# Adapter products over 64 rows each, two units at once on the row halves of TensorE

## The edit

`lora_h16` is compact: 128 tokens per group instead of 256 with a zero half, so the split into high and low parts takes one instruction per two groups on each engine instead of two. The second products are over 64 rows by 128 tokens. Units are handled in pairs: in the first pass (`lora_own`) unit m0 takes the upper row half and m1 the lower one, alternating; in the second pass (`lora_other`) the halves are exchanged. Each pass waits for a semaphore where it needs one. The order of TensorE's work changes: unit (2,1) gets its adapter products together with (3,1), around the transposes of the last two blocks of W2. On ScalarE `a2_high` moves ahead of the eviction of (2,1), on VectorE `x2_low(6)` moves behind the adapter weights' low parts. The early memset covers the high part only.

```diff
@@ -126,7 +126,7 @@
         lb16 = sb("lb16", [P, 2, NGA, T], F16)
         xt16 = sb("xt16", [P, 2, KC, NTOK], F16)
         lora_h = sb("lora_h", [P, NGA, P])
-        lora_h16 = sb("lora_h16", [P, 2, NGA, TA], F16)
+        lora_h16 = sb("lora_h16", [P, 2, NGA, P], F16)
         x2t16 = sb("x2t16", [P, 2, KC, NH, NB], F16)
         toep = sb("toep", [P, NH, 2, T], F16)
         zeros16 = sb("zeros16", [2 * NH, P], F16)
@@ -334,6 +334,7 @@
         half_mask_ready = sem("half_mask_ready")
         lh_hi = sem("lh_hi")
         lh_ready = sem("lh_ready")
+        lora_half = sem("lora_half")
         decay_ready = sem("decay_ready")
         mag_ready = sem("mag_ready")
         angle_ready = sem("angle_ready")
@@ -551,10 +552,7 @@
             def lora_high(i):
                 J = slice(2 * i, 2 * i + 2)
                 await_read(act, ("la", i))
-                for q in range(2):
-                    rows = slice(q * N, (q + 1) * N)
-                    ins = nc.scalar.activation(lora_h16[rows, 0, J, q * P:(q + 1) * P], lora_h[rows, J, :], ACT.Copy)
-                ins.then_inc(lh_hi, 1)
+                nc.scalar.activation(lora_h16[:, 0, J, :], lora_h[:, J, :], ACT.Copy).then_inc(lh_hi, 1)
 
             for i in range(NGA // 2):
                 lora_high(i)
@@ -596,7 +594,6 @@
                     w2t_high(0)
                     w2t_high(1)
                     wide_trig()
-                if (m, n) == (2, 1):
                     a2_high()
             w2t_high(2)
             w2t_high(3)
@@ -695,7 +692,7 @@
                 V.tensor_tensor(diag, diag, ident[:, :].unsqueeze(1).to_broadcast([P, KC, P]), ALU.add).then_inc(ready, 1)
 
             V.memset(half_pi[:, :], math.pi / 2)
-            V.memset(lora_h16[:, :, :, :], 0.0).then_inc(lora_zeroed, 1)
+            V.memset(lora_h16[:, 0, :, :], 0.0).then_inc(lora_zeroed, 1)
             V.memset(w0_diag[:, :, :], 0.0).then_inc(w0_zeroed, 1)
             dve.wait_ge(lane_ready, 1)
             V.tensor_scalar(lane_mod[:, 0:1], lane[:, :], NH - 1, None, ALU.bitwise_and)
@@ -837,11 +834,7 @@
             def lora_low(i):
                 dve.wait_ge(lh_hi, i + 1)
                 J = slice(2 * i, 2 * i + 2)
-                for q in range(2):
-                    rows, own = slice(q * N, (q + 1) * N), slice(q * P, (q + 1) * P)
-                    ins = V.tensor_tensor(lora_h16[rows, 1, J, own], lora_h[rows, J, :], lora_h16[rows, 0, J, own],
-                                          ALU.subtract)
-                ins.then_inc(lh_ready, 1)
+                V.tensor_tensor(lora_h16[:, 1, J, :], lora_h[:, J, :], lora_h16[:, 0, J, :], ALU.subtract).then_inc(lh_ready, 1)
 
             def both(v):
                 return v.unsqueeze(1).to_broadcast([NH, 2, N])
@@ -898,7 +891,6 @@
 
             w2t_low(0)
             w2t_low(1)
-            x2_low(6)
             await_unit(dve, ("z", 1))
             V.tensor_copy(zt[:, 2:4, :].rearrange("p a h -> p (a h)"), ps(("z", 1))[:, 0:2 * NH]).then_inc(free_of(("z", 1)), 1)
             dve.wait_ge(a2_hi, 1)
@@ -907,6 +899,7 @@
             dve.wait_ge(a2_hi, 2)
             V.scalar_tensor_tensor(awt[:, 1, :, P:AW], ps(("wrt", 0))[:, 0:KC * E].rearrange("p (k n) -> p k n", k=KC), WS,
                                    awt[:, 0, :, P:AW], ALU.mult, ALU.subtract).then_inc(free_of(("wrt", 0)), 1)
+            x2_low(6)
             x2_low(7)
             w2t_low(2)
             w2t_low(3)
@@ -1012,7 +1005,7 @@
 
             pe.wait_ge(lora_zeroed, 1)
             for _ in range(WARM):
-                mm(bank[0][:, :], lora_h16[:, 0, 0, 0:P], lora_h16[:, 0, 0:2, :].rearrange("p j n -> p (j n)"),
+                mm(bank[0][:, :], lora_h16[:, 0, 0, :], lora_h16[:, 0, :, :].rearrange("p j n -> p (j n)"),
                    start=True, stop=True)
 
 
@@ -1065,17 +1058,36 @@
                     product(ps(key)[:, :], [(lambda a: w1t[:, a, k, M], lambda b: xt16[:, b, k, n * HALF:(n + 1) * HALF])],
                             first=(k == 0), final=False)
 
-            def l1_lora(m, n):
-                key = ("l1", (m, n))
-                M = slice(m * P, (m + 1) * P)
-                per = HALF // TA
+            def lora_part(m, n, q, j, p, stop=False):
+
+                a, b = PARTS_USED[p]
+                rows = slice(q * N, (q + 1) * N)
+                c = (j - n * (HALF // TA)) * TA + q * P
+                return mm(ps(("l1", (m, n)))[:, c:c + P], lb16[rows, a, j, m * P:(m + 1) * P], lora_h16[rows, b, j, :],
+                          start=False, stop=stop)
+
+            per = HALF // TA
+
+            def lora_own(m0, m1, n):
+
                 for j in range(n * per, (n + 1) * per):
                     pe.wait_ge(lb_ready, j + 1)
                     pe.wait_ge(lh_ready, j // 2 + 1)
-                    c = (j - n * per) * TA
-                    pairs = [(lambda a: lb16[:, a, j, M], lambda b: lora_h16[:, b, j, :])]
-                    last = product(ps(key)[:, c:c + TA], pairs, first=False, final=(j == (n + 1) * per - 1))
-                last.then_inc(full_of(key), 1)
+                    for p in range(len(PARTS_USED)):
+                        lora_part(m0, n, 0, j, p)
+                        last = lora_part(m1, n, 1, j, p)
+                last.then_inc(lora_half, 1)
+
+            def lora_other(m0, m1, n, done):
+
+                pe.wait_ge(lora_half, done)
+                for j in range(n * per, (n + 1) * per):
+                    for p in range(len(PARTS_USED)):
+                        stop = j == (n + 1) * per - 1 and p == len(PARTS_USED) - 1
+                        last0 = lora_part(m0, n, 1, j, p, stop)
+                        last1 = lora_part(m1, n, 0, j, p, stop)
+                last0.then_inc(full_of(("l1", (m0, n))), 1)
+                last1.then_inc(full_of(("l1", (m1, n))), 1)
 
 
             for g in range(NG0 // 2):
@@ -1103,16 +1115,17 @@
                     last.then_inc(full_of(key), 1)
             l1_main(0, 1)
             l1_main(1, 1)
-            for m in range(KC):
-                l1_lora(m, 0)
-            l1_lora(0, 1)
-            l1_lora(1, 1)
+            lora_own(0, 1, 0)
+            lora_own(2, 3, 0)
+            lora_other(0, 1, 0, 1)
+            lora_own(0, 1, 1)
+            lora_other(2, 3, 0, 2)
 
             pe.wait_ge(eye_added2, 1)
             for k in range(2):
                 transposes(("w2t", k), [w2_nat[:, m, k * P:(k + 1) * P] for m in range(KC)], P)
+            lora_other(0, 1, 1, 3)
             l1_main(2, 1)
-            l1_lora(2, 1)
 
             pe.wait_ge(z_ready, 5)
             transposes(("z", 1), [zcat[:, i].rearrange("h c n -> h (c n)") for i in range(2, 4)], NH, NH)
@@ -1120,9 +1133,10 @@
             transposes(("a2t", 0), [a2_nat[:, k * P:(k + 1) * P] for k in range(KC)], P)
             transposes(("wrt", 0), [wr_nat[:, k * P:(k + 1) * P] for k in range(KC)], E, E)
             l1_main(3, 1)
-            l1_lora(3, 1)
+            lora_own(2, 3, 1)
             for k in range(2, KC):
                 transposes(("w2t", k), [w2_nat[:, m, k * P:(k + 1) * P] for m in range(KC)], P)
+            lora_other(2, 3, 1, 4)
             pe.wait_ge(b2_in, 16 * KC)
             transposes(("b2t", 0), [b2_nat[:, k].rearrange("p e r -> p (e r)") for k in range(KC)], P)
```

## The computation

```python
def _L1_cond_ref(x, adapter_mapping, W, b, lora_As, lora_Bs):
    R = 16; SCALING = 2.0
    base_out = jnp.einsum('bti,oi->bto', x, W) + b
    A = lora_As[adapter_mapping]          # (32, 512, 16)
    Bm = lora_Bs[adapter_mapping]         # (32, 16, 512)
    lora_h = jnp.einsum('bti,bir->btr', x, A)
    lora_out = jnp.einsum('btr,bro->bto', lora_h, Bm)
    return base_out + lora_out * SCALING
x = x + _L1_cond_ref(x, itok_B_0_23, L1_cond_W, L1_cond_b, L1_cond_lora_As, L1_cond_lora_Bs)
```

## Where the time went without the edit

| What | Before |
|---|---|
| median of 3 runs | 117.84 us (117.81 to 117.93) |
| the profiled execution | 118.64 us, its span 116.8 us |
| PE busy | 105.2 us (90%) x1083 |
| DVE busy | 80.8 us (69%) x226 |
| ACT busy | 53.2 us (46%) x94 |
| chain, by engine | PE 44%; DVE 38%; ACT 6%; DMA 4%; issue 4% |
| PE granted clock, 40 slices, in tenths | 9999589999999999999999999999999999999999 |
| memset of `lora_h16` (L698) | 0.912 us, starts at 1.1 us |
| warm-up products (L1015) | 18, first at 2.1 us, last at 7.2 us |
| transposes of the gated rows (L1009, `w_diag`) | 8 in 1.7 us, idle before them 0.6 us, released by DVE w_diag L954 |
| DVE, high-low correction of a unit (L812) | 8 in 5.7 us, 0.737 us each |

### Its profile

How to read it: one execution, slowest core, us unless ns; L and a number is a source line. 1 busy time by engine, 2 the same in 40 slices (tenths; PEclk the granted TensorE clock), 3 DMA queues, 4 the chain that set the end, 5 groups by cost and what they waited for, 6 DMA issues and landing times.

```text
span 116.8 us, 2828 instructions
## 1 busy us (share of the span) xinstructions
PE 105.2 (90%) x1083; PEld 64.0 (55%) x1083; DVE 80.8 (69%) x226; ACT 53.2 (46%) x94; POOL 18.2 (16%) x33
## 2 busy tenths in 40 slices
PE   2964999999999997997999999799999999999940
PEld 0324656654447645955599645354555546666740
DVE  5277889999999989899561599941225242877790
ACT  0031568679990693999099400114423222533200
POOL 6477787281000000000000000000000000000000
PEclk9999589999999999999999999999999999999999
DMA  0199988822399000000000000014999999998483
GB/s 6 50 399 269 299 242 218 254 45 65 88 359 132 6 0 0 3 0 6 0 0 0 6 0 3 0 19 90 283 367 349 348 350 349 348 350 294 136 241 115
DMA packets 23508, 17.77 MB, mean 152 GB/s; under 512 B 11532, under 2 KB 20160, under 8 KB 23496
## 3 DMA queue, kind: packets, MB, share of 16 engines
q1 hardware_dynamic: 22048, 15.85, 45.7%
q0 software_dynamic: 608, 1.20, 3.5%
q10 hardware_dynamic: 840, 0.56, 1.9%
HBM read 15.42 MB, written 2.18 MB: 151 GB/s over the span
## 4 chain that ended last, share of the span: by engine, by line
PE 44%; DVE 38%; ACT 6%; DMA 4%; issue 4%; SPq 0%
PE bank L1054 19%; PE bank L1191 10%; PE bank L1009 10%; PE bank L1029 5%; DMA slot_bc<-in_itok_B_dram 4%; ACT toep L570 3%; DVE x2t L812 2%; DVE toep L670 2%; DVE lb L804 2%; DVE la L799 2%; DVE toep L684 2%; DVE xt L736 2%; DVE ids L778 2%; DVE lora_h L842 1%; DVE arena L986 1%
## 5 line engine op out<-in xcount | busy, mean ns | idle before, releaser
L1054 PE MATMUL bank<-w2t,x2t 128*128 128x512 f16 x96 | 21.9, 379 | 0.0
L1054 PE MATMUL bank<-xt,w1t 128*128 128x512 f16 x96 | 21.4, 379 | 0.0
L1054 PEld LDWEIGHTS bank<-w2t,x2t 128*128 128x128 f16 x96 | 9.2, 98 | 10.8 <-ACT x_sb L621 0.3
L1054 PEld LDWEIGHTS bank<-xt,w1t 128*128 128x128 f16 x96 | 9.2, 98 | 10.5
L976 DVE TENSOR_TENSOR xt<-bank,xt 128x512 f16<-128x512 f32 x8 | 5.5, 691 | 13.3 <-ACT xt L626 13.3
L1191 PE MATMUL bank<-toep,xt 128*32 128x256 f16 (+3 forms) x408 | 14.4, 292 | 0.0
L1191 PEld LDWEIGHTS bank<-toep,xt 128*32 128x32 f16 x408 | 9.6, 97 | 4.7 <-issue 1.2
L626 ACT ACTIVATE xt<-bank 128x512 f16<-128x512 f32 x8 | 4.8, 595 | 11.4 <-PE bank L1009 11.4
L1029 PE MATMUL bank<-x_sb,w_diag 128*128 128x512 f32 x16 | 9.4, 684 | 0.0
L621 ACT ACTIVATE x_sb<-bank 128x512 f32<-128x512 f32 x8 | 4.8, 597 | 8.5 <-PE bank L1054 8.5
L456 POOL DMA_INDIRECT w_blocks<-in_L_cond_weights_dram,w_index x8 | 7.9, 983 | 3.7 <-issue 2.1
(11 more groups left out here) (157 smaller groups left out, 159.6 us busy)
## 6 DMA issues: line engine op xcount, KB each, us to landing
toep<-conv_kernels SPq DMA_DIRECT2D x8, 1024.0 KB, 12.3
arena<-in_L_cond_W_dram SPq DMA_DIRECT2D x2, 1024.0 KB, 6.2
x_sb<-in_x_dram SPq DMA_DIRECT2D x8, 256.0 KB, 3.7
out_dram<-arena SPq DMA_DIRECT2D x22, 64.0 KB, 2.1
arena<-in_L_cond_lora_As_dram SPq DMA_DIRECT2D x32, 32.0 KB, 1.9
out_dram<-arena ACTq DMA_DIRECT2D x6, 64.0 KB, 2.1
x_sb<-in_L_cond_A_dram SPq DMA_DIRECT2D x1, 256.0 KB
x_sb<-in_L_cond_B_dram SPq DMA_DIRECT2D x4, 64.0 KB, 5.2
```

Source lines behind the costliest of these rows:

```text
L1054: last = mm(dst, lhs(a), rhs(b), start=first and i == 0, stop=final and i == n - 1)
```

## Expected

VectorE first, then ScalarE were taken to bound the kernel. Earlier z, then TensorE work, put the last eviction 0.13 us later; a second eviction added 0.65 to 0.69, so about 0.8 us later overall: 118.6 us, range 117.8 to 119.4.

## On the chip

Run time went up by 1.6%.

| | Before | After |
|---|---|---|
| median of the executions | 117.89 us (117.81 to 118.08, 6) | 120.09 us (119.03 to 121.84, 6) |
| profiled execution, its span | 118.64 us, 116.8 us | 120.55 us, 118.8 us |
| instruction fetches on q8 | 8 | 9 |
| z transposes start | 53.97 us | 52.77 us |
| evictions of (2,1) and (3,1) | 54.08 and 58.56 us | 58.61 us, both |

The changed kernel is slower: the ratio is 1.016, with a 95% interval of 1.0098 to 1.0222. It also scatters more, over 2.8 us where the six executions of the kernel before lay within 0.3 us; only the profiled one took 118.64 us. The ratios here leave out executions more than 1.5% above the fastest of the same kernel (here the one of 121.84 us, without which the median is 119.62 us), the medians leave out none.

The account below looks back on a forecast made before the run.

Parts of the forecast that it names:

- the mechanism in the middle: Between z and the gates: z starts earlier, but ScalarE then has two evictions, so exponentials end about 0.8 us later.
- the step that ended the sum at the gates: Behind the exponentials: VectorE, the gates and the last stage move with them, about 0.8 us later; nothing further added.
- halving the VectorE subtractions brings z 0.87 us earlier: VectorE ahead of z: two of four subtractions (1.74 us for four) go, so z starts at 53.10 instead of 53.97.
- The correction that frees the bank for z: VectorE ahead of z: the third second-half correction frees the bank for the z transposes, starting at 53.97 after 0.69 us waiting.
- half-row products overlap like the column halves: TensorE adapter: twelve half-size products at 0.033 us each, 0.39 us a unit against 0.68; without overlap 0.5 us more, 119.1.
- the last eviction would start at 58.69 us and find two units: ScalarE at the layer's end: start 0.13 us later than 58.56, then two evictions instead of one, 0.65 to 0.69 more.
- the end moves by what the gates move: From gates to kernel end: the last stage shifts with the exponentials, about 0.8 us, and down products by about as much.
- the clock matters only near 13 us: Start: halved memset, warm-up 0.45 us earlier, slow-clock stretch shrinking by up to 1.2 us, 117.4 us; faster given chance 0.12.
- The sum's own move of the adapter products of (2,1): TensorE: unit (2,1), complete before the z wait with its eviction hidden, now finishes with (3,1) behind eight weight transposes.

## Looking back

### Why the prediction was wrong

The forecast was 118.6 us, between 117.8 and 119.4, slower; the kernel took 120.09 us (ratio 1.016, 1.0098 to 1.0222). The direction and the mechanism in the middle were right. What failed is the step that ended the sum at the gates, as if nothing behind the longer wait and nothing in the output transfers would cost more: it put at nothing a fall of TensorE's clock, which cost 1.69 us in each of two traces, and a later end of the output transfers, 1.54 us in the profiled execution.

**The main cause** of the slowdown is the place to which unit (2,1) moved. Before, it got its adapter products ahead of the z transposes, which wait for VectorE; now it waits for the main products of (3,1). With the same half-row products, but the pair (2,1), (3,1) taken up ahead of z, the kernel took 117.67 us, where the changed kernel with only its memset lengthened took 120.05 us and the kernel before 118.44 us on the same chip (ratios to before 0.9974 and 1.0098). From the adapter's subtractions to the gates the trace with the early pair takes 29.52 us, the changed kernel 31.68, with the clock at full speed in that stretch of both, and the kernel before 30.96. The late pair costs in two ways:

- ScalarE has two evictions at the end of the layer in place of one. From the start of z to the end of the last eviction it is 7.11 us, 5.28 before; z starts 1.20 us earlier, so 0.63 us are left. The exponentials (66.12 us, 65.50 before), the gated transposes (75.66, 75.03 before) and the last output sum (114.39, 113.74 before) all carry it.
- TensorE idles 1.36 us before z in place of 0.69, as the work that filled the time is gone. In two of three traces of the changed kernel (one of the two with the longer memset) the granted clock then fell to 0.50, 1.2 GHz, over the twelve main products behind z, which took 4.45 us in place of 2.76. With the idle time filled by five useless products the kernel took 119.46 us, without them 121.28 us on the same chip (before: 118.30 us), and its trace showed a clock of 1.00 there. Part of that difference may lie in the tail, which was 1.19 us shorter in the filled trace.

**The second cause** is the length of TensorE's program. The half-row form has 48 more matmuls and as many weight loads, 1,131 of each in place of 1,083, and the last of now nine fetches of its instructions falls on the last output transfers: two issues took 1.71 and 1.29 us in place of about 0.43, and the last one ended 2.88 us behind the last sum, 1.34 before. With the adapter as before and 44 more matmuls in the warm-up the same fetch and the same late tail came (2.37 us), at 118.96 us against 118.44 us, ratio 1.0041 (1.0000 to 1.0083). With the changed kernel's program lengthened by another 84 matmuls and weight loads, so that no fetch fell on the last transfers, the tail was back at 1.49 us in the trace, and the median at 119.52 us. The Trainium skill, Runtime: NRT & Kernel Launch, "Instruction fetch mechanics", says that the sequencer refills itself in 16 KiB blocks of 256 instructions by its own DMA queue, and that the cost is mostly hidden. The number of fetches agrees (nine in place of eight, 16 KB each); that the cost stays hidden holds here for TensorE, whose work from the gates to the last product took as long as before (35.7 us in both), and not for the engines that issued output transfers at that moment.

Point by point:

- That halving the VectorE subtractions brings z 0.87 us earlier: right, a little undersized. They took 0.76 us in place of 1.74, and z came 1.20 us earlier, 0.09 of it from before 44 us. The correction that frees the bank for z is the first of its half, that of unit (0,1), and not the third; it ends a row of three without a gap, so the time read for it was right.
- That half-row products overlap like the column halves, 0.39 us for twelve: right, 0.44 us from the first one's start to that of the next work. The Trainium skill, TensorEngine Tiling (Array Packing), "Key Properties", says that different tiles can load weights and multiply in parallel; the trace agrees, with 0.037 us for each product of 128 columns, where a whole one of 256 columns took 0.114 us.
- That the last eviction would start at 58.69 us and find two units, so that the gates come 0.8 us later: right, 58.61 us and 0.63 us later.
- That the end moves by what the gates move: this is the step that failed. From the gates to the last sum the shift stayed (0.65 us), but the queues of the output transfers added 1.54 us in the profiled execution. The count of instructions was taken as TensorE time alone.
- That the clock matters only near 13 us, through the warm-up, and only as a gain: this failed too. The memset shrank to 0.27 us and not to half of 0.91, and the warm-up began 0.80 us earlier, not 0.45. The slow stretch came earlier as well, near 10.5 us, but the start was no better and no worse in the profiled executions (VectorE split the next block of x at 22.47 us, 22.55 before), and a longer memset changed nothing (120.05 us, with a scatter from 118.68 to 122.08). The sum's own move of the adapter products of (2,1) left TensorE idle for longer before z, and it priced nothing for the clock behind that.

In the first result the two executions with a mean clock of 0.993 took 119.03 and 119.11 us. The kernel before, 0.6 for the second eviction and about 0.5 for the tail give 117.89 + 0.6 + 0.5 = 119.0 us, still within the forecast range; the four others, at 0.968 to 0.982, took 119.62 to 121.84 us. On the chip on which the wait was filled the same terms give 118.30 + 0.6 + 0.5 = 119.4 us for the kernel with the wait filled, measured 119.46; the changed kernel as it is lies 1.8 us above, beside 1.69 us that the slow products took in its trace. The 0.6 is from the traces of the first result, and the 0.5 is the difference of medians with 44 more matmuls in the warm-up, so the sums are estimates.

Open is how often and where the clock falls. The profiled execution of the first result kept it behind z, though the idle time there was the same 1.36 us, and had its slow stretch near 10.5 us; so what the clock cost behind z in that result is not shown. Open too is the rest of the scatter: one execution of the changed kernel took 120.04 us with a mean clock of 1.000, a microsecond over the fastest of the first result. The tail's lateness varied between 1.97 and 3.16 us in the traces with the late fetch, which may be all of it.

### What to carry to other kernels

When products are paired to save engine time, look at what the pairing delays: a unit that was finished ahead of a wait had its eviction for free and kept TensorE busy, and both are lost if it waits for its partner. Work taken off an engine ahead of a wait that stays makes the wait longer; see what clock the next products get. Count instructions as well as time: a longer program moves every later fetch, and in a kernel that ends with a full transfer queue, look whether the last fetch meets the last transfers.

### What the runs showed of the hardware

- After an idle time of 1.36 us on TensorE and some 1.1 us of small transposes, the granted clock fell to 0.50 over the next products in two of the three traces with that idle time. In the five traces with 0.29 to 0.69 us of idle time there it did not.
- While an instruction fetch of 16 KB came in near the end, one transfer issue on each of two other engines' queues took 0.8 to 1.7 us, where an issue else takes 0.43 us, and both ended within 0.02 us of each other. This held in all eight traces, wherever the fetch fell between 108.5 and 114 us.
- Twelve products of 64 rows by 128 columns, alternating between the row halves and two banks, take 0.44 us, weight loads included.
- The warm-up of 18 products took 6.88 us in the changed kernel, begun at 1.30 us, and 5.52 us in the kernel before, begun at 2.10 us; its products took 634 ns in the median in place of 379. An earlier start is not enough for that: begun at 1.30 us it took 6.06 us in another trace of the same kernel. The transposes behind it waited for VectorE until 10.38 us (10.37 before), so that nothing was gained or lost.
